# Stage 1 of a transformer block: attention's first loads over three chunks, quantised weights in four loads, feature blocks and statistics a tile sooner

**Profile.** One profiled execution on the slowest core, in us unless ns is written; L12 is line 12 of the kernel. 1 busy time (PEld: TensorE's weight loads), 2 busy tenths in 40 slices (PEclk: granted clock), 3 DMA queues, 4 the chain that ended last, 5 costly groups with the idle time before them and its releaser, 6 DMA issues.

```text
span 3800.2 us, 49835 instructions
## 1 busy us (share of the span) xinstructions
PE 3756.5 (99%) x18430; PEld 2609.8 (69%) x18430; DVE 2431.9 (64%) x4053; ACT 1806.9 (48%) x3222; POOL 2016.0 (53%) x685
## 2 busy tenths in 40 slices
PE   8999999999999999999999999999999999999998
PEld 7787775445555555555555555888888888888887
DVE  6577568888888888888888884333343444344443
ACT  3222225666666666666666666433333333333333
POOL 1000005999999999999999997422222222222221
PEclk9999999999999999999999999999999999999999
DMA  8777875667766776777677664111111111111110
GB/s 301 238 238 227 258 228 139 136 145 159 162 145 157 165 157 142 161 161 158 142 162 164 151 154 142 62 37 50 39 51 45 58 45 37 45 37 45 37 45 23
DMA packets 218953, 479.38 MB, mean 126 GB/s; under 512 B 22760, under 2 KB 61672, under 8 KB 202584
## 3 DMA queue, kind: packets, MB, share of 16 engines
q1 hardware_dynamic: 200568, 344.08, 31.7%
q0 software_dynamic: 18144, 132.13, 16.9%
HBM read 225.36 MB, written 117.60 MB: 90 GB/s over the span
## 4 chain that ended last, share of the span: by engine, by line
PE 87%; DVE 6%; DMA 4%; issue 1%; ACT 1%; SPq 1%; POOL 0%; DVEq 0%; POOLq 0%; ACTq 0%
PE psum L1224 13%; PE psum L670 13%; PE psum L1238 13%; PE psum L568 7%; PE psum L570 7%; PE psum L569 7%; PE psum L1879 6%; PE psum L1875 6%; PE psum L1877 6%; PE psum L1265 4%; PE psum L1251 1%; DMA qk_parts<-qk_out 1%; DVE max_part L1047 1%; DMA spread<-token_stats 1%; DVE qk_out L1102 1%
## 5 line engine op out<-in xcount | busy, mean ns | idle before, releaser
L1047 DVE TENSOR_REDUCE max_part<-psum 128x1 f32<-128x512 f32 x2048 | 1261.7, 682 | 124.4 <-PE psum L670 112.5
L1480 POOL TENSOR_TENSOR probs_round<-probs_round,probs_round 128x2048 f32<-128x2048 f32 x189 | 888.3, 4700 | 29.4 <-PE psum L1238 24.3
L670 PE MATMUL psum<-k_stack,q_stack 96*128 96x512 f32 x2048 | 775.6, 408 | 5.2 <-DVE max_part L1047 1.5
L2044 DVE TENSOR_TENSOR g_parts<-g_full,g_parts 128x512 fp32r<-128x512 f32 x256 | 268.7, 1050 | 796.3 <-ACT g_parts L1933 796.3
L1224 PE MATMUL psum<-q_stack,k_stack 98*128 98x512 f32 x2048 | 773.1, 413 | 0.8 <-ACT probs_round L1358 0.5
L1358 ACT ACTIVATE probs_round<-psum 128x512 f32<-128x512 f32 x1024 | 543.2, 611 | 385.9 <-PE psum L1224 385.8
L1358 ACT ACTIVATE probs<-psum 128x512 f32<-128x512 f32 x1024 | 551.5, 598 | 154.0 <-PE psum L1224 127.7
L1480 POOL TENSOR_TENSOR probs_round<-probs_round,probs 128x2048 f32<-128x2048 f32 x124 | 568.7, 4587 | 9.7
L1929 ACT ACTIVATE g_full<-psum,cols 128x512 f32<-128x512 f32 x256 | 176.6, 690 | 802.1 <-PE psum L570 801.7
L1224 PEld LDWEIGHTS psum<-q_stack,k_stack 98*128 98x128 f32 x2048 | 378.4, 190 | 240.3 <-ACT probs_round L1358 67.2
L2140 POOL TENSOR_TENSOR y_out<-y_out,rows 128x512 f32<-128x512 f32 x60 | 77.1, 1285 | 858.0 <-DVE y_out L2079 858.0
(11 more groups left out here) (186 smaller groups left out, 4964.3 us busy)
## 6 DMA issues: line engine op xcount, KB each, us to landing
probs<-probs POOLq DMA_DIRECT2D x126, 1024.0 KB, 8.2
qk_parts<-qk_out SPq DMA_DIRECT2D x128, 512.0 KB, 5.3
k_stack<-qk_parts SPq DMA_DIRECT2D x96, 512.0 KB, 6.7
q_stack<-qk_parts SPq DMA_DIRECT2D x192, 256.0 KB, 7.4
v_rows<-v_out SPq DMA_DIRECT2D x64, 256.0 KB, 3.1
v_group<-v_rows SPq DMA_DIRECT2D x32, 512.0 KB, 10.5
gated_attention<-gated SPq DMA_DIRECT2D x64, 256.0 KB, 2.9
x<-in_x SPq DMA_DIRECT2D x16, 1024.0 KB, 9.3
```

The lines of the kernel that those rows point to most:

```text
L670: pe.matmul(psum[:, SMAX[at.turn % 3], :], q_stack[u % 3][0:PARTS, h, i * P:(i + 1) * P], k_stack[G % 2][0:PARTS, h, kh * CH:(kh + 1) * CH ...
L1047: dve.reduce_max(max_part[:, n:n + 1], psum[:, SMAX[at.turn % 3], :], AX.X).then_inc(dve_smax, 1)
L1480: pool.tensor_tensor(total[:, :, :], total[:, :, :], probs(u, kt)[:, :, :], ALU.add).then_inc(pool_sum, 1)
```

**Old kernel.**

| | before |
|---|---|
| median of 3 runs | 3804.76 us (3803.78 to 3806.65) |
| the profiled execution's own time | 3802.16 us |
| its span in the profile | 3800.2 us |
| granted TensorE clock, mean | 0.997 of full speed |
| PE busy | 3756.5 us (99%) |
| DVE busy | 2431.9 us (64%) |
| POOL busy | 2016.0 us (53%) |
| ACT busy | 1806.9 us (48%) |

**Computes.**

```python
tp = silu(cond) @ Wt + bt                       # shift, scale, gate for both halves
h = layernorm(x, g1, be1) * (1 + scale_msa) + shift_msa
qkv = h @ Wqkv + bqkv
x = x + gate_msa * (softmax(q @ k.T * 32 ** -0.5) @ v @ Wproj + bproj)
h = layernorm(x, g2, be2) * (1 + scale_mlp) + shift_mlp
x = x + gate_mlp * (gelu(h @ W1 + b1) @ W2 + b2)
scale, shift = split(quantised(cond) @ quantised(w_proj).T + b_proj)
out = rmsnorm(x, rms_weight) * (1 + scale) + shift
```

**Change tried.** Attention's first loads (three key stacks, two query stacks, values, `Wproj`) leave tiles 0 to 4 of chunk 12 and are issued over chunks 12, 13 and 14. The load of `w_projT` becomes four loads after four consecutive side steps. Each feature block but those of the first chunk is made a tile sooner. The statistics come ahead of the first value tile's eviction instead of behind it, and their store and load go one value tile sooner. The two row folds of the quantised product take two side steps instead of one.

```diff
-        FEATURE_AT = {2: 0, 4: 1, 6: 2, 7: 3}
+        def feature_at(c, j):
+            if c == NC - 1:
+                return None
+            return ({1: 0, 3: 1, 5: 2, 6: 3} if c else {3: 0, 4: 1, 6: 2, 7: 3}).get(j)
...
-            return {10: 2, 11: 3, 13: 5, 57: 43}.get(step)
+            return {10: 2, 11: 3, 13: 5, 14: 6, 15: 7, 16: 8, 58: 43}.get(step)
...
-                    if c == NC - 4:
-                        sp_early_load(sp, j)
+                    sp_early_load(sp, c, j)
...
-                    if c + 2 < NC and i == 1:
+                    if c + 2 < NC and i == 0:
                         store_stats(sp, c + 2)
-                    elif c + 2 < NC and i == 3:
+                    elif c + 2 < NC and i == 2:
                         load_stats(sp, c + 2)
...
-                sp.dma_start(wp[:, :, :],
-                             t["w_projT"].rearrange("(k p) r -> p k r", p=P)).then_inc(a_wp, 16)
+                load_wp_part(sp, 0)
...
+            elif k in (6, 7, 8):
+                load_wp_part(sp, k - 5)
...
+        def load_wp_part(sp, k):
+            sp.dma_start(wp[:, k, :], t["w_projT"][k * P:(k + 1) * P, :]).then_inc(a_wp, 16)
+
-        def sp_early_load(sp, j):
-            if j == 0:
+        def sp_early_load(sp, c, j):
+            if (c, j) == (NC - 4, 1):
                 sp.wait_ge(a_rows, 48)
                 for i in range(3):
                     sp.wait_ge(a_qk[i], 16 * ((2 * 2 * KD + 2 - i) // 3))
-                load_keys(sp, 0)
-            elif j == 1:
-                load_q(sp, 0)
-            elif j == 2:
-                load_q(sp, 1)
-            elif j == 3:
+                load_keys(sp, 0, (0,))
+            elif (c, j) in ((NC - 4, 3), (NC - 4, 5)):
+                load_keys(sp, 0, (j // 2,))
+            elif c == NC - 3 and j in (1, 5):
+                load_q(sp, j // 5)
+            elif (c, j) == (NC - 2, 1):
...
                 load_values(sp, 0)
-            elif j == 4:
+            elif (c, j) == (NC - 2, 4):
                 sp.dma_start(probs_own[0][:, :, :],
                              t["Wproj"].rearrange("(k p) n -> p k n", p=P)).then_inc(a_wproj, 16)
...
-                    dve.wait_ge(a_wp, 16)
+                    dve.wait_ge(a_wp, 16 * KD)
...
-                for n in range(2):
-                    dve.wait_ge(pe_side, 7 + n)
-                    dve_fold_rows(dve, emb[:, n, :], out_bias[:, n, :], 2 + n, (SIDE, TR[0])[n])
+                dve.wait_ge(pe_side, 7)
+                dve_fold_rows(dve, emb[:, 0, :], out_bias[:, 0, :], 2)
+            elif k == 44:
+                dve.wait_ge(pe_side, 8)
+                dve_fold_rows(dve, emb[:, 1, :], out_bias[:, 1, :], 3, TR[0])
...
-                    if j in FEATURE_AT and not last:
-                        dve_feature(dve, c + 1, FEATURE_AT[j])
-                        dve_feature_lo(dve, c + 1, FEATURE_AT[j])
+                    if feature_at(c, j) is not None:
+                        dve_feature(dve, c + 1, feature_at(c, j))
+                        dve_feature_lo(dve, c + 1, feature_at(c, j))
                     dve_side_work(dve, side_step(c, j))
+                if c + 2 < NC:
+                    dve_statistics(dve, c + 2)
...
                     dve.tensor_tensor(v_out[n % 3][:, :], psum[:, bank1(c * 12 + 8 + i), :],
                                       bv[:, :], ALU.add).then_inc(dve_evict1, 1)
-                    if i == 0 and c + 2 < NC:
-                        dve_statistics(dve, c + 2)
```

More of the change, by code:

```diff
@@ L515, in sp_early_load, with load_keys @@
                 load_values(sp, 0)
-            elif j == 4:
+            elif (c, j) == (NC - 2, 4):
                 sp.dma_start(probs_own[0][:, :, :],
                              t["Wproj"].rearrange("(k p) n -> p k n", p=P)).then_inc(a_wproj, 16)
-        def load_keys(sp, G):
+        def load_keys(sp, G, parts=(0, 1, 2)):
             b, g = divmod(G, NG)
             at = D + g * P
-            for n, part in enumerate((0, 1, 0)):
+            for n in parts:
+                part = n % 2
                 sp.dma_start(
@@ L780, in act_stage1 @@
                                    bias=cols[:, BQK + j:BQK + j + 1]).then_inc(act_qk, 1)
-                    if j in FEATURE_AT and not last:
-                        act_feature(act, c + 1, FEATURE_AT[j])
+                    if feature_at(c, j) is not None:
+                        act_feature(act, c + 1, feature_at(c, j))
                     step = side_step(c, j)
```

**Predicted.** It took TensorE to bound stage 1, so only its idle or slower-clocked stretches could be won: 14.3 us at most, less 2 us staying and 2.4 us new cost, about 10 us, giving 3795 us, range 3789 to 3802 us.

**Outcome.** The kernel needs nearly the same time, 0.18% less.

The changed kernel takes 3797.87 us (17 runs, 3792.05 to 3799.8) against 3804.07 us for the kernel before in the same comparison: a ratio of 0.9982, 95% interval [0.9976, 0.9988], or about 6 us less. The profiled execution took 3798.4 us, with a span of 3796.5 us.

What follows compares the result with a forecast made beforehand.

Steps and rivals of the forecast that it cites:

- Attention's first loads, issued together around chunk 12, hold up a store, stall TensorE and lower its clock: 7.5 us: Around chunk 12: a store took 14.70 us behind key and query loads; idle 3.49 and 2.29 us, lower clock 1.7 us.
- The single load of the quantised weights costs 4.3 us near 166 us: From 160 to 180 us: a store took 9.09 us; 2.53 us idle and 1.8 us by a clock of 0.91.
- Two other waits for the last feature block, 2.5 us, go with the sooner blocks: Chunks' first matmuls: of four waits, 7.3 us, two not counted already, 2.5 us together, should go with blocks a tile sooner.
- 2 us of the stalls stay: Stage 1: some 2 us of the 14.3 us stays, since moved loads still share the queue with stores that kept it nearly full.
- The statistics ahead of the first value tile cost 2.4 us near 130 us, and five banks hide them elsewhere: From 120 to 140 us, where VectorE lags: statistics of 2.39 us make TensorE wait about 2.4 us longer; hidden elsewhere.
- The sum: Whole kernel: 14.3 us to be had, less 2 us staying and 2.4 us new cost, about 10 us won.
- the first term: Around chunk 12: attention's early loads cost TensorE 7.5 us in idle time and lower clock.
- the second: From 160 to 180 us: the load of the quantised weights costs TensorE 4.3 us in idle time and lower clock.

**Why the prediction was right in its direction, and where its sum failed.**

The prediction said: at most 14.3 us of stalls to win in stage 1, 2 us of it to stay, 2.4 us of new cost, so 10 us faster, 3795 us. Measured: about 6 us faster, 3797.87 us.

- *Attention's first loads, issued together around chunk 12, hold up a store, stall TensorE and lower its clock: 7.5 us.* Right, and the main cause of the outcome: moving these loads alone brings the kernel to 3792.14 us, ratio 0.9969 [0.9958, 0.9981], and undoing only that move in the changed kernel leaves 3802.32 us, 0.9995 [0.9986, 1.0004]. The size was too low: stage 1 ended 8.9 us sooner in the trace of the first of these, and its median is 11.1 us below that of the kernel before in the same comparison. That is so although some 0.4 us of the 7.5 us were counted twice, as a part of the lower clock fell into idle time (from 474 to 476 us TensorE worked for 0.13 us, at a granted clock of 0.81).
- *The single load of the quantised weights costs 4.3 us near 166 us.* Right in its mechanism: with only that load cut in four the stall is gone, and the time is 3799.12 us, 0.9988 [0.9979, 0.9997]. But on top of the moved early loads it brought nothing that could be measured (3792.58 us against 3792.14 us); five and six runs do not rule out that a part adds.
- *Two other waits for the last feature block, 2.5 us, go with the sooner blocks.* Right: the windows around 366 and 403 us have no idle time left.
- *2 us of the stalls stay.* Wrong: none of it stayed from 160 to 180 us or from 460 to 480 us.
- *The statistics ahead of the first value tile cost 2.4 us near 130 us, and five banks hide them elsewhere.* Right in kind: the wait for that eviction grew from 1.8 us in two waits to 3.40 us in one, 1.6 us more, and the only other one after 30 us in stage 1 is 0.7 us. With the statistics alone put back it was 0.86 us.
- *The sum.* This is the step that failed: it took the statistics for the only new cost. It left out that a feature block made a tile sooner stands ahead of other work on the engine that makes it, and needs its own inputs a tile sooner. At chunk 2 TensorE waits for ScalarE to copy the norm rows out of a shared bank. ScalarE now does a feature block first, and waits for VectorE to make it; and the first block was 1.9 us later than before, because its statistics were. That wait grew from 1.14 to 5.73 us, and half the clock behind it cost 1.8 us more: with a microsecond lost earlier and 0.7 us at the next wait, TensorE was 8 us behind the kernel before at 124 us (the microsecond can be the spread of single executions). With the copy put ahead of the block the copy began 1.76 us after the block instead of 4.94 us, and the wait was 3.41 us, though 1.75 us of that fall came from TensorE's arriving later; the time was 3791.28 us, 0.9968 [0.9956, 0.9981], but its one trace did not show where that gain is.

That the forecast lies within 3 us of the measured time is in part luck. Both moves of loads together won 11.8 us, as much as their two terms add up to, but because the first term was too low and the second added nothing that could be measured. And the 2 us that were taken off for stalls that did not stay make up for a part of the cost that was left out; without them the sum would have given 3793 us, 5 us too little.

How much the part left out costs in all can be bounded. With the moved loads (both kinds) and nothing else the kernel takes 3792.58 us, with the sooner blocks, sooner statistics and split folds on top 3797.87 us: on balance these three cost about 5 us, though the sooner blocks remove 2.4 us of waits near 366 and 403 us. With the blocks sooner and the statistics not, it takes 3809.91 us. The sooner blocks were not tried with nothing beside them, and neither were the split folds, so the 5 us are not divided among the three. With the four loads' gain of some 4 us beside it, this agrees with the kernel in which only the early loads were put back, which cannot be told from the kernel before.

Why the late statistics were late is seen in part only. Their 4 KB store was issued 1.6 us sooner than before and landed 3 us later: the DMA engines were full from 90 to 96 us (a busy share of 1.05, 1.06 and 0.98 in windows of 2 us), where before they were emptying (0.88, 0.74, 0.52). The Trainium skill, "DMA: Bandwidth & Descriptors", section "Queues, rings and completion order", says that each DMA engine takes the descriptors of a ring in order; the trace agrees in that this store, small as it is, took 7.10 us. The delay does not come from the statistics being sooner: with them put back the store still took 7.0 us. In the four traces of kernels with the sooner blocks it took 5.7 to 7.5 us, in the four without them 2.5 to 3.7 us (one execution each), so the delay goes with the sooner blocks. By which transfers ahead of it was not isolated. Open is also why the changed kernel and the one with the loads alone differ by 2.5 us at the end of stage 1 in the traces and by 5.3 us in their medians; behind that point the profiled executions take from 3205 to 3210 us, and the longest is that of the changed kernel.

**What to carry to other kernels.**

Before a piece of work is moved a slot sooner, list what the same engine does in that slot and who waits for it, and when the piece's own inputs land: here the slot held a copy that TensorE waited for. A burst of loads on a shared queue is worth spreading where a store behind it frees a buffer on the critical path; that alone took 3792.14 us, against 3797.87 us for the whole change. Measure the removal of two stalls together before summing them: with only the load of the quantised weights cut in four, the trace's later stall grew from 5.8 to 7.6 us of idle time, and with both removed the second brought nothing that could be measured.

**What the runs showed of the hardware that was not expected.**

The same idle time does not always cost clock. In the trace of the changed kernel TensorE was idle 3.40 us near 141 us, and the granted clock stayed at 1.00 from 140 to 160 us. With ScalarE's copy of the norm rows put ahead of its feature block, TensorE was idle 3.36 us at the same place, and then these windows followed (stretch, length, busy PE, PEld, DVE, ACT, POOL, clock, DMA, GB/s):

```profile
142.00:144.00 2.00, 1.24 (x3) 1.05 (x4) 1.89 (x3) 0.78 (x2) 0.00 (x0) 0.50 0.21 78
144.00:146.00 2.00, 2.00 (x6) 1.52 (x6) 0.74 (x2) 0.00 (x0) 0.00 (x0) 0.50 1.02 279
146.00:148.00 2.00, 2.00 (x6) 1.56 (x5) 0.61 (x1) 0.00 (x0) 0.00 (x0) 0.50 0.30 96
```

At 0.50 the stretch of 2 us holds 6 matmuls instead of 10 or 11. About 5.8 us of work at half the clock lose some 2.9 us, so by these windows a stall of 3.4 us cost either 3.4 us or an estimated 6.3 us. What decided between the two was not isolated. It may be one reason why executions of one kernel differ by several microseconds (3792.05 to 3799.8 us for the changed one), and why one trace did not rank two kernels 5 us apart.
